# Splitting the turned score maxima of an attention kernel on GpSimd instead of VectorE

## The chip, the cores and the metric

The kernel runs on one core of one Trainium2 chip. The metric is the device time of one execution in microseconds (us). A change is judged by the median of several runs of both kernels on the same chip.

## The reference, cut to what matters

One layer of a transformer: causal attention with 16 heads of 8 numbers each, a layernorm, a mixture of 14 experts with the best two per token, and a second layernorm. x is 8 batches of 512 tokens of 128 numbers.

```python
scores = jnp.einsum('bnqd,bnkd->bnqk', Q, K) * scale
causal = jnp.tril(jnp.ones((Tv, Tv), dtype=bool))
scores = jnp.where(causal, scores, -jnp.inf)
attn = jax.nn.softmax(scores, axis=-1)
out = jnp.einsum('bnqk,bnkd->bnqd', attn, V)
...
x = _layernorm(x + attention(x));  x = _layernorm(x + experts(x))
```

The softmax needs, for each head and each query, a number near the row's maximum to subtract ahead of the exponential. The change concerns the way of these maxima.

## The kernel before, in words

Five engines run programs of their own, in the order in which they are written, and meet by semaphores only. There are 8 batches; each has 4 groups (c = 0 to 3) of 4 heads. A *step* (b, c) is one pass of every engine's body. It has ten slots, k = 0 to 9, one for each score bank of 128x512.

Each group's scores are made twice. First TensorE makes them with the queries on the partitions, in five units (lines 985 and 998), and VectorE reduces each unit to the negated maxima (reduce_unit, line 1349). This runs two groups ahead: in step (b, c) the units of the second group on are reduced, at slots 1, 3, 5, 7 and 9. After the fifth unit VectorE's split_maxima turns the group's maxima, 16 columns on 128 partitions, into rows: it casts them to bf16 (line 1374), takes the difference to the f32 number as a second bf16 (line 1376), and transposes both parts together in blocks of 32x32 (line 1382). In the next step, ahead of the exponential of slot 3 (M_AT = 3), ScalarE issues two small transfers (line 853) that put the two rows of parts into qst, the stacked queries. There the keys' rows of ones subtract the maximum when TensorE makes the scores for the second time, with the keys on the partitions (score_bank, line 951). That bank's head waits for the transfers at slot 0 of the group's own step.

ScalarE then takes the exponential of each bank (line 808), bank by bank, from two buffers: score_bank k waits for exponential k - 2. ScalarE also takes over the parts of q and k (line 820), the values (lines 830 and 832), and the rows of the first layernorm (line 842, slots 6 and 8 of c = 2).

GpSimd clears the upper triangle in the blocks that need it, with three instructions for each half p of a step (line 691): the first two wait for the fourth exponential of the half, the third for the fifth. Behind the masks of a half stand, in program order, the work that the step gives GpSimd: from batch 2 on, scatters of token rows to the experts' regions (line 751: two at (c, p) = (0, 1), one at (1, 0), one at (1, 1), two at (2, 0) and two at (2, 1); batch 7 has two, three and three, at (0, 1), (1, 0) and (1, 1)); the addition of the bias at (0, 0) (line 720); at (1, 1), ahead of the masks, the reciprocal spread of the layernorm (lines 669 to 675), which waits for VectorE's statistics at slot 8 of c = 1; and at the end of c = 2 the ids (lines 731 and 734). TensorE multiplies the masked probabilities with the values a step later (line 1037, slots 6 and 9).

After the eighth batch the experts run, tile by tile, and the second layernorm ends the kernel.

The lines that fix where the maxima are passed on are ScalarE's

```python
if k == M_AT and live(owner(b, c, "m")[0]):
    _, oc, n = owner(b, c, "m")
    act.wait_ge(S["m_turned"], n + 1)
```

where owner(b, c, "m") is the group after (b, c), and score_bank's wait for m_rows.

Of the kernel before, what the change touches and what calls it, by code (L numbers as in the profile page):

```python
# [5 lines left out]
ALU = mybir.AluOpType  # L6
ACT = mybir.ActivationFunctionType
AX = mybir.AxisListType
F32 = mybir.dt.float32
F32R = mybir.dt.float32r  # L10
BF16 = mybir.dt.bfloat16
# [3 lines left out]
def post_ln_attention_moe(nc, x, xT, WqT, bq, WkT, bk, WvT, bv, WoT, bo, gateT, w1, b1T, w2, b2, out):  # L15
# [12 lines left out]
    P = 128  # L28
# [3 lines left out]
    NG = H // 4  # L32
# [30 lines left out]
    with ExitStack() as ctx:  # L63
        def sb(name, shape, dt=F32):
            return ctx.enter_context(nc.sbuf_tensor(name, shape, dt))

        def sem(name):
# [42 lines left out]
        qst = sb("qst", [P, NG, 2, T], BF16)  # L110
        kst = sb("kst", [P, NG, 2, 2, T], BF16)
        vst = sb("vst", [P, NQ, H, 32])
        nmax = sb("nmax", [P, NG, 16])

        nmq = sb("nmq", [P, 2, 32], BF16)
        nmrows = sb("nmrows", [P, 2, 32], BF16)
        probs = sb("probs", [P, 2, 2, 5 * T])


# [99 lines left out]
            picks_ready picked stacked_act stacked_dve  # L219
            idents_ready masks_ready iota_ready const_ready scratch_src scratch_set   # L220
            st_zeroed xT_loaded xTv_loaded x_loaded xbo_ready
            q_parts k_parts q_left k_left q_stored k_stored m_high m_split m_turned
            m_rows st_filled exp_done s_filled s_reduced masked
            pv_first pv_filled rz_ready o_ready
            gate_loaded wo_loaded bias_means gate_centred w_turned w_turned_out wo_gated gate_folded bv_widened bo_folded lg_copied lg_link
# [31 lines left out]
        TWO = 2 * STRIP  # L257
# [45 lines left out]
        def live(b):  # L303

            return 0 <= b < B
# [13 lines left out]
        def ahead(b, c, n):  # L319

            return b + (c + n) // NG, (c + n) % NG
# [294 lines left out]
        def _(pool):  # L616
# [59 lines left out]

            def body(b, odd):
                for c in range(NG):
                    if live(b):
                        n = (b * NG + c) * NBANK  # L680
                        for p in range(2):
# [27 lines left out]
                        put_out(OUT_AHEAD, OUT_FIRST)  # L709
                    if c == 3 and b == B:  # L710
                        send(b - 1, 1 - odd, range(TOPK * NQ))

            def add_bias(b):

# [28 lines left out]
            def send(b, odd, these):  # L743

                if 0 in these:
                    pool.wait_ge(S["pos_ready"], b + 1)
                    pool.wait_ge(S["x1_ids"], TOPK * (b + 1))
                    pool.wait_ge(S["x1b_ready"], b + 1)
                for n in these:
                    k, i = n // NQ, n % NQ  # L750
                    pool.indirect_dma_start(
                        xs_dram, bass.IndirectOffsetOnAxis(pos[:, odd, k, i:i + 1], 0), x1s[odd][k][:, i, :], None,
                        bounds_check=DUMP - 1).then_inc(scattered[odd], 16)
# [43 lines left out]
        def _(act):  # L797
# [47 lines left out]
            def body(b, odd):  # L845
                for c in range(NG):
                    for k in range(NBANK):
                        if k == M_AT and live(owner(b, c, "m")[0]):

                            _, oc, n = owner(b, c, "m")  # L850
                            act.wait_ge(S["m_turned"], n + 1)
                            for part_of in range(2):
                                act.dma_start(qst[6 + part_of:P:64, oc, :, :].rearrange("h e (s r) -> h e s r", r=STRIP),
                                              nmrows[part_of:P:2, oc % 2, :]).then_inc(S["m_rows"], 16)
                        item = MISC.get((c, k - 1) if k else (c - 1, NBANK - 1))
                        if item in ("va", "vb") and live(owner(b, c, item)[0]):
                            keep_values(owner(b, c, item)[0], item, odd)
# [422 lines left out]
        def _(dve):  # L1280
# [18 lines left out]
            dve.wait_ge(S["scratch_src"], 3)  # L1299
            dve.tensor_copy(filler[:, 1, :], turned[:, 0:1].to_broadcast([P, 2 * T])).then_inc(S["scratch_src"], 1)  # L1300
            dve.memset(mean_w[:], 1.0 / D).then_inc(S["const_ready"], 1)
            for h in range(2):
                dve.memset(kst[64 * h:64 * h + 64, :, 1 - h, :, :], 0.0).then_inc(S["st_zeroed"], 1)

# [38 lines left out]
            def reduce_unit(b, c, u):  # L1343
                n = (b * NG + c) * NUNIT + u

                dve.wait_ge(S["s_filled"], 2 * n + 2)
                ps = ps_s[:, (c + u) % 2]
                for t, at in UNIT_PARTS[u]:
                    last = dve.tensor_reduce(nmax[:, c, 2 * t:2 * t + 2], ps[:, :, at:at + TWO * (t + 1)], AX.X,  # L1349
                                             ALU.max, negate=True)  # L1350
                last.then_inc(S["s_reduced"], 1)

# [14 lines left out]
                    dve.wait_ge(S["o_ready"], n + 1)  # L1367
                    dve.transpose(onT_sb[:], o_sb[:].rearrange("p n w -> p (n w)")).then_inc(drained["on"], 1)

            def split_maxima(b, c):  # L1370
                n = b * NG + c
                dve.wait_ge(S["s_reduced"], NUNIT * (n + 1))
                split = nmq[:, c % 2, :].rearrange("p (s two) -> p two s", two=2)
                dve.tensor_copy(split[:, 0, :], nmax[:, c, :]).then_inc(S["m_high"], 1)
                dve.wait_ge(S["m_high"], n + 1)
                dve.tensor_tensor(split[:, 1, :], nmax[:, c, :], split[:, 0, :], ALU.subtract
                                  ).then_inc(S["m_split"], 1)
                dve.wait_ge(S["m_split"], n + 1)
                if not (n < 2):

                    dve.wait_ge(S["m_rows"], 32 * (n - 1))
                dve.transpose(nmrows[:, c % 2, :], nmq[:, c % 2, :]).then_inc(S["m_turned"], 1)

            def last_ids():

# [240 lines left out]
            def body(b, odd):  # L1626
                for c in range(NG):
# [4 lines left out]
                    for k in range(NBANK):  # L1632
                        if k in UNIT_AT and live(sb_):
                            reduce_unit(sb_, sc_, UNIT_AT[k])
                            if UNIT_AT[k] == NUNIT - 1:
                                split_maxima(sb_, sc_)
                        if k == OT_AT and live(ahead(b, c, -2)[0]):
                            normalise(*ahead(b, c, -2))
                        if (b, c) == (0, 2) and k - 1 in FOLD_AT:
# [115 lines left out]
```

## Time and profile before

| | |
|---|---|
| median of 3 runs | 485.88 us (484.51 to 488.03) |
| the profiled execution | 485.67 us |
| its span, first to last instruction | 483.9 us |
| mean granted TensorE clock | 0.967 of full |
| busy: TensorE, VectorE, ScalarE, GpSimd | 83%, 80%, 68%, 57% of the span |

In the trace PE is TensorE, PEld its weight loads, DVE VectorE, ACT ScalarE, POOL GpSimd, and ACTq the queue from which ScalarE issues transfers. L853 is line 853 of the kernel. A bracket behind a row gives the engine's idle time ahead of it and who ended it. Attention takes the span up to about 325 us, 38 us a batch in the steady part; the experts and the end take the rest.

### The profile page before, as it was taken

Reading aid. Unit: us, or ns where it says so; the run is one execution under the profiler, and the core shown is the slowest. Engines: PE = TensorE matmul, PEld = TensorE weight load, DVE = VectorE, ACT = ScalarE, POOL = GpSimd, SP = SyncE. Lnnn points to the kernel's source line nnn. Section 1 sums busy time; section 2 is a strip of 40 time slices with the busy share of each in tenths; the row PEclk is TensorE's granted clock in tenths of the full one; section 3 lists DMA queues with packets and bytes.
Section 4 is the critical chain, followed back from the end, with each engine's and each line's share of the span. In section 5 each row is a group of like instructions: output and inputs, shape, how many; then the busy total and the mean of one; then the engine's idle time right before and its main releaser. Section 6 shows DMA issues by size and latency. Waiting matters only on the chain.

```text
span 483.9 us, 20536 instructions
## 1 busy us (share of the span) xinstructions
PE 401.4 (83%) x8282; PEld 263.8 (55%) x8282; DVE 386.6 (80%) x1042; ACT 326.7 (68%) x778; POOL 277.0 (57%) x443
## 2 busy tenths in 40 slices
PE   7688998999899889989989889889589888984870
PEld 2354555455455446445545445347488777884760
DVE  7788788999999998999999999877877665640291
ACT  5176776876876876777777666685689887870055
POOL 7023243345835844746646664785777777777173
PEclk9999999999999999999999999999889999997995
DMA  6547487644444444355364232024344333320663
GB/s 200 173 128 231 126 283 218 188 147 146 129 152 132 144 149 146 115 159 167 90 188 149 81 109 62 27 75 112 108 131 116 102 98 91 86 80 27 216 198 108
DMA packets 77501, 65.18 MB, mean 135 GB/s; under 512 B 12102, under 2 KB 71757, under 8 KB 77408
## 3 DMA queue, kind: packets, MB, share of 16 engines
q1 hardware_dynamic: 68240, 55.01, 38.2%
q0 software_dynamic: 4512, 8.54, 5.5%
q8 instruction: 66, 1.08, 1.0%
q10 hardware_dynamic: 4656, 0.34, 0.7%
q14 instruction: 27, 0.22, 0.2%
HBM read 36.88 MB, written 25.46 MB: 129 GB/s over the span
## 4 chain that ended last, share of the span: by engine, by line
DVE 41%; PE 22%; DMA 10%; issue 9%; ACT 6%; POOL 6%; SPq 4%; ACTq 1%; DVEq 0%; POOLq 0%
DVE nmax L1349 23%; PE psum L951 7%; PE psum L1037 5%; POOL o_dram L759 4%; DMA o_dram<-probs,xs 3%; ACT probs L808 3%; PE psum L985 3%; DVE ov L1358 3%; DMA experts<-o_dram 3%; DMA xs<-xs_dram 3%; PE psum L1192 2%; PE psum L1209 2%; DMA qst<-nmrows 2%; SPq L421 1%; ACT xr L940 1%
## 5 line engine op out<-in xcount | busy, mean ns | idle before, releaser
L808 ACT ACTIVATE probs<-psum 128x512 f32<-128x512 f32 x320 | 182.9, 598 | 72.8 <-PE psum L951 62.4
L1349 DVE TENSOR_REDUCE nmax<-psum 128x2 f32<-128x1024 f32 (+7 forms) x256 | 180.8, 746 | 15.9 <-PE psum L998 15.6
L691 POOL TENSOR_SCALAR_AFFINE_SELECT probs<-probs 128x512 f32<-128x512 f32 x186 | 85.0, 485 | 114.7 <-ACT probs L808 113.5
L951 PE MATMUL psum<-qst,kst 128*32 128x512 bf16 (+3 forms) x2048 | 121.1, 304 | 11.8 <-ACT probs L808 8.9
L985 PE MATMUL psum<-kst,qst 128*32 128x512 bf16 (+7 forms) x2048 | 98.7, 288 | 6.4 <-DVE nmax L1349 4.4
L759 POOL DMA_INDIRECT o_dram<-probs,xs x77 | 78.2, 1015 | 27.1 <-issue 18.4
L1037 PE MATMUL psum<-probs,vst 128*32 128x512 f32 (+3 forms) x1024 | 81.1, 437 | 0.0
L951 PEld LDWEIGHTS psum<-qst,kst 128*32 128x32 bf16 x2048 | 44.6, 96 | 64.5 <-ACT probs L808 42.4
L998 PE MATMUL psum<-bmask,bident 128*32 128x64 bf16 (+2 forms) x1280 | 65.4, 199 | 0.0
L985 PEld LDWEIGHTS psum<-kst,qst 128*32 128x32 bf16 x2048 | 46.4, 97 | 27.4 <-DVE nmax L1349 9.8
L998 PEld LDWEIGHTS psum<-bmask,bident 128*32 128x32 bf16 x1280 | 34.8, 98 | 13.5
L1037 PEld LDWEIGHTS psum<-probs,vst 128*32 128x32 f32 x1024 | 27.5, 111 | 16.1 <-issue 13.0
L940 ACT ACTIVATE xr<-xr,fin_off,fin_rs 128x128 f32<-128x128 f32 x32 | 12.6, 480 | 32.0 <-POOL fin_off L787 32.0
L906 ACT ACTIVATE xsT<-psum 128x128 f32<-128x128 f32 x77 | 21.2, 275 | 16.8 <-PE psum L1184 14.4
L1184 PE MATMUL psum<-ident,xs 128*128 128x128 f32 x77 | 23.3, 302 | 11.1 <-DMA xs<-xs_dram 10.3
L914 ACT ACTIVATE hT_sb<-psum,w_cur 128x128 f32<-128x128 f32 x80 | 25.0, 364 | 3.4 <-PE psum L1192 3.2
L1209 PE MATMUL psum<-w_cur,hT_sb 128*128 128x128 f32 x160 | 25.0, 280 | 2.1 <-DVE probs L1582 2.1
L1592 DVE COPY w_cur<-experts 128x642 f32 x40 | 21.3, 538 | 6.1 <-DVE probs L1582 1.5
L926 ACT ACTIVATE probs<-ident,gw 128x128 f32<-128x128 f32 x64 | 25.6, 399 | 0.0
L1192 PE MATMUL psum<-xsT,w_cur 128*128 128x128 f32 x160 | 25.0, 280 | 0.0
L914 ACT ACTIVATE hT_sb<-psum,kst 128x128 f32<-128x128 f32 x74 | 23.1, 364 | 2.7 <-PE psum L1192 2.4
L820 ACT ACTIVATE k<-psum,bk_sb 128x512 bf16<-128x512 f32 x24 | 16.4, 682 | 12.5 <-issue 9.2
(220 smaller groups left out, 667.8 us busy)
## 6 DMA issues: line engine op xcount, KB each, us to landing
kst<-dk SPq DMA_DIRECT2D x62, 128.0 KB, 3.2
qst<-dq SPq DMA_DIRECT2D x31, 256.0 KB, 3.3
xs<-xs_dram SPq DMA_DIRECT2D x77, 66.0 KB, 1.9
experts<-o_dram SPq DMA_DIRECT2D x7, 512.0 KB, 4.3
dk<-k SPq DMA_DIRECT2D x7, 384.0 KB, 2.8
dq<-q SPq DMA_DIRECT2D x7, 384.0 KB
xT_sb<-in_xT SPq DMA_DIRECT2D x8, 256.0 KB, 3.4
xTv_sb<-in_xT SPq DMA_DIRECT2D x8, 256.0 KB, 4.8
```

Source lines behind the costliest of these rows:

```text
L691: pool.affine_select(out=view, in_=view, compare_op=ALU.is_ge, fill=0.0, base=0, pattern=[[0, view.shape[1]], [1, P]], channel_multiplier= ...
L759: pool.indirect_dma_start(o_dram, bass.IndirectOffsetOnAxis(xs[:, u, D:D + 1].bitcast(I32), 0), y_sb[:, u, :], None, bounds_check=TOPK * N ...
L808: act.activation(probs[:, c % 2, p, kk * T:(kk + 1) * T], ps_t[:, k % 2, :], ACT.Exp, scale=SCALE).then_inc(S["exp_done"], 1)
L914: last = act.activation(hT_sb[:, j % RING, P * ch:P * ch + P], psum[:, 2 + j % 2, P * ch:P * ch + P], ACT.Gelu, bias=expert(j)[:, B1_AT + ...
L926: act.activation(diag[:, q, k, i, :], ident[:], ACT.Copy, scale=gw[:, 4 + k, q * NQ + i:q * NQ + i + 1]).then_inc(S["diag_ready"], 1)
L951: last = pe.matmul(out[32 * g:32 * g + 32], stationary[:, 32 * g:32 * g + 32], moving, skip_group_check=True, **flags)
L985: pe.matmul(bank[32 * g:32 * g + 32, at:at + w], qst[:, c, e, first:first + STRIP], kst[:, c, h, e, 0:w], start=(at == 0), stop=False, ski ...
L998: last = pe.matmul(diag_blocks[32 * g:32 * g + 32], bident[:, 0:STRIP], bmask[:, 0:len(UNIT_PARTS[u]), 0:masked], start=False, stop=True, ...
L1037: last = pe.matmul(ps_o[32 * g:32 * g + 32, P * j:T], vst[:, j, 4 * c + g, :], probs[:, c % 2, g // 2, at:at + w], start=(j == 0), stop=(j ...
L1192: last = pe.matmul(psum[:, 2 + first % 2, P * ch:P * ch + P], expert(first)[:, P * ch:P * ch + P], xsT[:, first % RING, :], start=True, st ...
L1209: last = pe.matmul(y_bank(second), hT_sb[:, second % RING, P * ch:P * ch + P], expert(second)[:, W2_AT + P * ch:W2_AT + P * ch + D], start ...
L1349: last = dve.tensor_reduce(nmax[:, c, 2 * t:2 * t + 2], ps[:, :, at:at + TWO * (t + 1)], AX.X, ALU.max, negate=True)
```

## The change

VectorE only turns the maxima, in f32: the reductions write them into every second column of a tile whose other columns are set to zero once, and the transpose takes 32 columns of it to nmt. GpSimd makes both bf16 parts from the turned tile, at the head of its step, for the group after the step's own. ScalarE's transfers wait for GpSimd's second part, and both read the even partitions of nmrows, one part each.

```diff
-        nmax = sb("nmax", [P, NG, 16])
-        nmq = sb("nmq", [P, 2, 32], BF16)
-        nmrows = sb("nmrows", [P, 2, 32], BF16)
+        nmax = sb("nmax", [P, NG, 16, 2])
+        nmt = sb("nmt", [P, 2, 32])
+        nmrows = sb("nmrows", [P, 2, 2, 32], BF16)
...
             def body(b, odd):                                   # GpSimd
                 for c in range(NG):
+                    if live(ahead(b, c, 1)[0]):
+                        split_maxima(*ahead(b, c, 1))
                     if live(b):
...
+            def split_maxima(b, c):
+                n = b * NG + c
+                pool.wait_ge(S["m_turned"], n + 1)
+                if not (n < 2):
+                    pool.wait_ge(S["m_rows"], 32 * (n - 1))
+                rows = nmrows[:, c % 2]
+                pool.tensor_copy(rows[:, 0, :], nmt[:, c % 2, :]).then_inc(S["m_split"], 1)
+                pool.wait_ge(S["m_split"], 2 * n + 1)
+                pool.tensor_tensor(rows[:, 1, :], nmt[:, c % 2, :], rows[:, 0, :], ALU.subtract
+                                   ).then_inc(S["m_split"], 1)
...
-                            act.wait_ge(S["m_turned"], n + 1)    # ScalarE
+                            act.wait_ge(S["m_split"], 2 * (n + 1))
                             for part_of in range(2):
                                 act.dma_start(qst[6 + part_of:P:64, oc, :, :].rearrange("h e (s r) -> h e s r", r=STRIP),
-                                              nmrows[part_of:P:2, oc % 2, :]).then_inc(S["m_rows"], 16)
+                                              nmrows[0:P:2, oc % 2, part_of, :]).then_inc(S["m_rows"], 16)
...
+            dve.memset(nmax[:], 0.0)                            # VectorE, prologue
...
-                    last = dve.tensor_reduce(nmax[:, c, 2 * t:2 * t + 2], ps[:, :, at:at + TWO * (t + 1)], AX.X,
+                    last = dve.tensor_reduce(nmax[:, c, 2 * t:2 * t + 2, 0], ps[:, :, at:at + TWO * (t + 1)], AX.X,
...
-            def split_maxima(b, c):
+            def turn_maxima(b, c):
                 n = b * NG + c
                 dve.wait_ge(S["s_reduced"], NUNIT * (n + 1))
-                split = nmq[:, c % 2, :].rearrange("p (s two) -> p two s", two=2)
-                dve.tensor_copy(split[:, 0, :], nmax[:, c, :]).then_inc(S["m_high"], 1)
-                dve.wait_ge(S["m_high"], n + 1)
-                dve.tensor_tensor(split[:, 1, :], nmax[:, c, :], split[:, 0, :], ALU.subtract
-                                  ).then_inc(S["m_split"], 1)
-                dve.wait_ge(S["m_split"], n + 1)
                 if not (n < 2):
-                    dve.wait_ge(S["m_rows"], 32 * (n - 1))
-                dve.transpose(nmrows[:, c % 2, :], nmq[:, c % 2, :]).then_inc(S["m_turned"], 1)
+                    dve.wait_ge(S["m_split"], 2 * (n - 1))
+                dve.transpose(nmt[:, c % 2, :], nmax[:, c, :, :].rearrange("p s two -> p (s two)")
+                              ).then_inc(S["m_turned"], 1)
```

## Rows read from the trace of the kernel before

**Rows 1.** The page's head.

```profile
span 483.9 us, 20536 instructions
```

**Rows 2.** Busy time in one steady batch: PE, PEld, DVE, ACT, POOL, clock, DMA.

```profile
230.00:268.00 38.00, 34.07 (x920) 19.34 (x916) 36.31 (x94) 27.93 (x56) 22.45 (x40) 1.00 0.45 136
```

**Rows 3.** The chain that ended last, by line, 226 to 266 us.

```profile
by line: DVE nmax L1349 47.6%; issue 7.8%; PE psum L951 5.9%; PE psum L1037 5.4%; DVE ov L1358 5.1%; PE psum L985 2.7%; DVE o_sb L1362 2.4%; ACT probs L808 2.1%; DVE rz L1360 2.0%; DVE tmp L1471 1.9%; DVE hot_first L1480 1.8%; DVE nmq L1376
```

**Rows 4.** VectorE's timeline at the end of (5, 2): start, length, instruction.

```profile
243.07 0.18 DVE L1374 CAST nmq<-nmax 128x16 bf16<-128x16 f32 x1
243.28 0.18 DVE L1376 TENSOR_TENSOR nmq<-nmax,nmq 128x16 bf16<-128x16 f32 x1
243.49 0.21 DVE L1382 STREAM_TRANSPOSE nmrows<-nmq 128x32 bf16<-128x32 bf16 x1
```

**Rows 5.** GpSimd's timeline in batch 5.

```profile
224.94 0.98 POOL L751 DMA_INDIRECT xs_dram<-x_odd_first,pos  x1 [0.30 <-issue]
...
233.08 0.22 POOL L669 TENSOR_SCALAR vpe<-mv 128x4 f32<-128x4 f32 x1 [3.67 <-DVE mv L1417]
...
236.41 1.10 POOL L751 DMA_INDIRECT xs_dram<-x_odd_first,pos  x1 [0.18 <-issue]
...
241.32 1.40 POOL L691 TENSOR_SCALAR_AFFINE_SELECT probs<-probs 128x512 f32<-128x512 f32 x3
...
245.58 0.26 POOL L734 TENSOR_SCALAR slot<-slot 128x8 f32<-128x8 f32 x1
...
250.55 1.35 POOL L691 TENSOR_SCALAR_AFFINE_SELECT probs<-probs 128x512 f32<-128x512 f32 x3 [3.29 <-ACT probs L808]
```

**Rows 6.** ScalarE's timeline in batch 5: issues of the maxima, one exponential.

```profile
215.26 1.06 ACTq L853 DMA_DIRECT2D qst<-nmrows  x2
...
225.12 0.52 ACTq L853 DMA_DIRECT2D qst<-nmrows  x1
...
234.50 1.06 ACTq L853 DMA_DIRECT2D qst<-nmrows  x2
...
240.98 0.58 ACT L808 ACTIVATE probs<-psum 128x512 f32<-128x512 f32 x1
...
243.74 1.12 ACTq L853 DMA_DIRECT2D qst<-nmrows  x2
...
253.31 1.06 ACTq L853 DMA_DIRECT2D qst<-nmrows  x2
```

**Rows 7.** Groups of GpSimd instructions by shape: busy, mean ns of one.

```profile
L720 POOL TENSOR_TENSOR xbo<-xb,bo_bc 128x512 f32<-128x512 f32 x7 | 9.0, 1279 | 0.0
...
L734 POOL TENSOR_SCALAR slot<-slot 128x8 f32<-128x8 f32 x7 | 1.8, 258 | 0.6
...
L731 POOL CAST x_even_first<-slot 128x4 int32<-128x4 f32 x4 | 0.8, 194 | 0.0
```

**Rows 8.** TensorE's idle times in its timeline, and one stretch's clock.

```profile
228.47 0.69 PE L951 MATMUL psum<-wo_sb,onT_sb 128*32 128x142 f32 x16 [0.66 <-DVE y L1432]
...
236.26 0.40 PE L951 MATMUL psum<-qst,kst 128*32 128x512 bf16 x4 [0.59 <-ACT probs L808]
...
246.13 0.40 PE L951 MATMUL psum<-k,nident 128*32 128x512 bf16 x4 [1.35 <-ACT k L820]
...
21.58 0.40 PE L951 MATMUL psum<-k,nident 128*32 128x512 bf16 x4 [2.44 <-ACT k L820]
...
22.00:24.00 2.00, 1.81 (x48) 1.05 (x44) 1.29 (x2) 1.25 (x2) 0.00 (x0) 0.57 0.63 208
```

**Rows 9.** Timelines of ScalarE and GpSimd in batches 1 and 7.

```profile
74.06 0.51 ACTq L853 DMA_DIRECT2D qst<-nmrows  x1
...
82.60 1.06 ACTq L853 DMA_DIRECT2D qst<-nmrows  x2
...
300.93 0.52 ACTq L853 DMA_DIRECT2D qst<-nmrows  x1
...
308.98 0.22 POOL L669 TENSOR_SCALAR vpe<-mv 128x4 f32<-128x4 f32 x1 [1.22 <-DVE mv L1417]
...
310.33 1.06 ACTq L853 DMA_DIRECT2D qst<-nmrows  x2
...
315.00 0.98 POOL L751 DMA_INDIRECT xs_dram<-x_odd_second,pos  x1 [0.30 <-issue]
```

More of the change, by code:

```diff
@@ L221, in post_ln_attention_moe @@
             st_zeroed xT_loaded xTv_loaded x_loaded xbo_ready
-            q_parts k_parts q_left k_left q_stored k_stored m_high m_split m_turned
+            q_parts k_parts q_left k_left q_stored k_stored m_split m_turned
             m_rows st_filled exp_done s_filled s_reduced masked
@@ L1635, in body @@
                             if UNIT_AT[k] == NUNIT - 1:
-                                split_maxima(sb_, sc_)
+                                turn_maxima(sb_, sc_)
                         if k == OT_AT and live(ahead(b, c, -2)[0]):
```

## The prediction

> **What bounds the kernel now.** I began with the page (one core, span 483.9 us of 485.67 for the profiled execution [rows 1]), then cut the span by batch. In the steady batches VectorE is busy 36.3 of 38.0 us, TensorE 34.1, ScalarE 27.9 and GpSimd 22.5, TensorE at full clock [rows 2]. The chain that ended last runs through VectorE's reductions of the maxima for 47.6% of a steady batch, and through its other lines for much of the rest [rows 3]. So VectorE is first in line, with TensorE 2 us behind it. On that view alone, taking work off VectorE is worth time. The question is what the work meets on GpSimd, so I read the order in which each engine reaches it: VectorE's own timeline [rows 4], GpSimd's [rows 5] and ScalarE's [rows 6] over the same batch (the sixth, b = 5).
>
> **What it takes off VectorE.** Cast, difference and turn start at 243.07, 243.28 and 243.49 [rows 4], so two steps of 0.21 us go, 0.42 us a group and 13.4 us in 32 groups. The turn becomes f32 instead of bf16 on the same 32 columns; nothing in the trace prices that exactly. One bound is today's 0.21, the other twice that, as for twice the bytes; I take the lower, since both turns move 32 elements. The reductions still write two numbers, only apart; nothing. One memset of 128 columns is added in the prologue, where VectorE has gaps; nothing.
>
> **What it puts on GpSimd.** Two operations on 128x32 a group. Between a GpSimd operation of 8 columns (258 ns) and one of 512 with two inputs (1279 ns) [rows 7], a straight line puts 32 columns at 0.31 us; without slope it is 0.2 to 0.26. With the links between them I take 0.6 us for the pair from the moment GpSimd is free, 0.5 to 0.8 as bounds. Here GpSimd's small operations take about what VectorE's do.
>
> The Trainium skill (GPSIMD Engine Reference, section "Performance versus the Vector engine") speaks against such a move: it calls GpSimd the wrong place for ordinary elementwise work and VectorE roughly twice as fast. By that the pair would take twice VectorE's 0.18 us each, with links some 0.8 us, and the sum below would rise by 0.2 at each of 15 late splits, 3 us. These rows do not show the factor at so few columns; nothing below rests on it.
>
> **Where it stands in GpSimd's queue.** This is the point that decides. ScalarE issues the two transfers of a group's maxima ahead of the fourth exponential of a step (c, 3), and everything of ScalarE behind them waits. Today they wait for VectorE's turn of the step before. After the change they wait for GpSimd, and GpSimd splits only at the head of its step c, that is behind the masks of step c-1 and behind whatever follows those: the scatters, the reciprocal spread, the ids. In batch 5 ScalarE issues at 225.12, 234.50, 243.74 and 253.31 [rows 6]. GpSimd is free for the split at 225.92 (end of the second scatter), 237.51 (end of the scatter behind the reciprocal spread), 245.84 (end of the ids) and 251.90 [rows 5]. With the split it is late by 1.4, 3.6 and 2.7 us at three steps of four, and in time at the fourth. Behind the held issue stand the step's exponentials; TensorE's score banks, two ahead at most, wait for those, and VectorE's reductions for TensorE's units. The transfers themselves have cover: TensorE needs them at the head of the next step, seven exponentials on, and those are held with them. GpSimd's own new wait, for the turn, holds only its next masks; its wait for the rows' transfers and VectorE's for the split before last are two groups old and cost nothing.
>
> These delays don't simply add up, because GpSimd's next masks wait for exponentials that are now later. I follow the loop from one split to the next, with today's distances:
> - c = 0 to 1: from the issue at 215.26 to GpSimd free at 225.92 are 10.66, with the split 11.3; today 9.86. Price 1.4.
> - c = 1 to 2: from the issue at 225.12 to the start of the reciprocal spread at 233.08 are 7.96. That path goes through TensorE and VectorE, and 0.66 of it is TensorE waiting for a late VectorE [rows 8], which by then will have caught up: 7.3. From there to GpSimd free are 4.43, the split 0.6: 12.3; today 9.38. Price 2.9 (2.5 with a further 0.4 of VectorE's lag gone, 3.6 with nothing gained).
> - c = 2 to 3: the last exponential ends 241.56, 7.06 after the issue; a last mask piece of 0.5; from the end of that mask (242.72) to 245.84 two scatters and the ids, 3.12; the split: 11.3; today 9.24. Price 2.1.
> - c = 3 to 0: GpSimd is ready before ScalarE; 9.57 as today.
>
> That is 6.4 us a batch (5.7 to 7.7 with those ends and the split at 0.5 and 0.8), in a loop that GpSimd sets: what VectorE gives back, 1.7 us a batch, is no longer on the path. The cover that the split would have needed, 9.4 us of a step, is used up by masks that come at its end and by scatters of 1 us each behind them.
>
> **TensorE's clock.** In the third and fourth step TensorE has 0.59 and 1.35 us of idle now, and gets 2.9 and 2.1 more: about 3.5 us each. An idle time of 1.35 leaves the granted clock at full. One of 2.44 us at 21.58 is followed by a mean of 0.57 in 22 to 24, so by the lower of the two levels (1.2 GHz) for most of it [rows 8]. I expect the lower level for part of the time behind these two waits. Of 3 us at half clock 1.5 us are lost; behind the third step's wait ScalarE's two layernorm pieces cover most of it, behind the fourth's nothing does. Bounds 0 and 2.3 us a batch; I take 1.0, since part of the low stretch will fall into the wait itself.
>
> **The sum.** Scatters run in batches 2 to 7, the reciprocal spread and ids from batch 1 on.
> - Batches 2 to 6: 5 x (6.4 + 1.0) = 37.0.
> - Batch 1, no scatters: the loop c = 1 to 2 less the scatter (1.27) is 11.0 against 8.54 there (74.06 to 82.60) [rows 9]: 2.4.
> - Batch 7: c = 0 to 1 0.8. In c = 1 three scatters stand behind the first mask and three behind the second. From the issue at 300.93 to the spread at 308.98 are 8.05, less 0.7; from there to the end of the last scatter at 315.98 are 7.0; the split 0.6: 15.0 against 9.40 [rows 9], 5.6. Of the 6.4 I take 5.5, as GpSimd is late there already.
> - Before batch 1 GpSimd is idle most of the time and VectorE's 0.42 counts: at most 3.4 in eight groups, I take 1.0 back.
>
> 37.0 + 2.4 + 5.5 - 1.0 = 43.9, on the profiled execution's 485.67: 529.6. The median of the runs is 0.2 us higher; 530. With the low ends (28.5 + 1.5 + 4.5 - 3.4) it is 517, with the high ones (50 + 3 + 7.5) 546; the ends for batches 1 and 7 are in the proportion of the loop's own.
>
> **The rivals.**
> *Absorbed.* TensorE has two score banks filled ahead and VectorE two units, and today's chain is bound by VectorE; each batch would then pay only its largest hold, 3.6 less the 0.7 of TensorE's wait for VectorE, and catch up in the fourth step. That gives 5 x 2.9 + 2.4 + 5.5 - 1.0 = 21: 507. For it speaks that TensorE has 4 us of idle a batch; against it that the masks and scatters behind each hold start later too.
> *Clock.* The lower level covers the third loop's TensorE part as well, and follows the 1.4 us hold of the second step: 4 us a batch instead of 1.0, 15 more: 545.
> *In time (the other side).* If GpSimd finishes its split before ScalarE's issue, nothing waits and VectorE's 13.4 us count for the 70% of a batch in which it is the chain: about 476. The point from which this decides is GpSimd's free time less than 0.6 us ahead of ScalarE's issue; it holds at c = 0 only, and in batch 0.
> *It does not do what it says.* A turn of twice the time would return half of VectorE's gain; with GpSimd setting the pace that changes nothing.
>
> **How the numbers follow.** Forecast (517 to 546) 0.70, absorbed (500 to 513) 0.12, clock (540 to 560) 0.12, in time 0.04, holds and gains cancelling within 1% 0.02. One per cent, 4.9 us, is about what a measurement of this kernel can tell from no change; its three runs lie within 3.5 us. The range reaches into both neighbours, 507 to 548. Faster 0.04, same 0.02, slower 0.94.
>
> **What would show it.** ScalarE's issue of the maxima should begin within 0.2 us of the end of GpSimd's difference at c = 1, 2 and 3 of every batch from 2 on, some 12.3, 11.3, 9.6 and 11.3 us apart; ScalarE's idle time there should name GpSimd; VectorE's share should fall from 95% to about 78% of a batch of 45 us; TensorE's windows should show a granted clock below 1.00 behind the holds. In batch 7 the issue at c = 2 should stand 15 us behind the one before. Wrong would be: issues still 9.2 to 9.9 us apart, or a split of far over 0.8 us, or scatters that no longer precede it.

## The result, and the profile after

| | before | after |
|---|---|---|
| median of the runs | 487.47 us (10 runs) | 542.83 us (10 runs, 539.84 to 545.13) |
| ratio | | 1.1133 [1.1094, 1.1172] |
| the profiled execution, its span | 485.67, 483.9 us | 543.57, 541.8 us |
| mean granted TensorE clock | 0.967 | 0.913 |

The changed kernel is 11% slower; 530 us was predicted, with a range of 507 to 548. The chain that ended last, by line, over one steady batch of the kernel after (247 to 295 us), answers to [rows 3]:

```profile
by line: issue 14.8%; PE psum L966 14.3%; PE psum L1052 13.3%; ACT probs L823 11.4%; PE psum L1000 9.4%; ACTq L868 7.5%; POOL probs L693 7.5%; POOL xs_dram L766 7.4%; DVE nmax L1365 2.7%; ACT q L835 2.6%; PE psum L1013 1.8%; POOL nmrows L72
```

VectorE's reductions went from 47.6% of the chain to 2.7%. TensorE's products and ScalarE's exponentials lead the chain, and GpSimd's masks (L693) and scatters (L766) and ScalarE's issue of the maxima (ACTq L868) stand there now, which the old chain's longest shares did not hold. The work that the change took off VectorE is no longer what the kernel waits for.

GpSimd's timeline at three of the four splits of that batch, answering to [rows 5]:

```profile
256.78 0.97 POOL L766 DMA_INDIRECT xs_dram<-x_odd_first,pos  x1 [0.30 <-issue]
257.75 0.22 POOL L723 CAST nmrows<-nmt 128x32 bf16<-128x32 f32 x1
258.06 0.24 POOL L725 TENSOR_TENSOR nmrows<-nmt,nmrows 128x32 bf16<-128x32 f32 x1
...
268.78 1.10 POOL L766 DMA_INDIRECT xs_dram<-x_odd_first,pos  x1 [0.18 <-issue]
269.90 0.22 POOL L723 CAST nmrows<-nmt 128x32 bf16<-128x32 f32 x1
270.20 0.24 POOL L725 TENSOR_TENSOR nmrows<-nmt,nmrows 128x32 bf16<-128x32 f32 x1
...
283.11 0.26 POOL L749 TENSOR_SCALAR slot<-slot 128x8 f32<-128x8 f32 x1
283.43 0.21 POOL L723 CAST nmrows<-nmt 128x32 bf16<-128x32 f32 x1
283.73 0.24 POOL L725 TENSOR_TENSOR nmrows<-nmt,nmrows 128x32 bf16<-128x32 f32 x1
```

ScalarE's timeline at the issues, answering to [rows 6]:

```profile
258.33 1.06 ACTq L868 DMA_DIRECT2D qst<-nmrows  x2
...
270.48 1.06 ACTq L868 DMA_DIRECT2D qst<-nmrows  x2
271.59 1.09 ACT L823 ACTIVATE probs<-psum 128x512 f32<-128x512 f32 x2 [4.14 <-issue]
...
284.00 1.08 ACTq L868 DMA_DIRECT2D qst<-nmrows  x2
285.12 0.60 ACT L823 ACTIVATE probs<-psum 128x512 f32<-128x512 f32 x1 [3.27 <-issue]
```

Read the two together. The difference ends at 258.30, 270.44 and 283.97, and ScalarE issues at 258.33, 270.48 and 284.00, 0.03 to 0.04 us behind it each time. Ahead of each split stands the scatter or the ids, and no idle time. The exponentials behind the held issue show 4.14 and 3.27 us of idle, 1.06 to 1.08 of which is the issue itself. The bracket says "issue" and not GpSimd: the instruction that waited is the issue of a transfer, which is no busy instruction, so the releaser has to be read from the other engine's timeline.

TensorE's clock, in windows of the kernel after that run from one issue to the next, and four of 1 us. The columns are those of [rows 2]:

```profile
247.09:258.33 11.24, 10.66 (x304) 6.40 (x296) 10.00 (x22) 8.43 (x18) 6.53 (x11) 1.00 0.59 179
258.33:270.48 12.15, 7.95 (x223) 4.47 (x216) 10.49 (x29) 5.65 (x10) 6.94 (x14) 1.00 0.34 100
270.48:284.00 13.52, 10.39 (x208) 5.30 (x208) 8.18 (x21) 7.58 (x15) 7.75 (x15) 0.75 0.27 84
284.00:294.72 10.72, 8.36 (x192) 4.64 (x196) 5.84 (x16) 6.68 (x13) 3.18 (x8) 0.84 0.33 100
247.09:294.72 47.63, 37.36 (x920) 20.82 (x916) 34.51 (x85) 28.34 (x56) 24.39 (x48) 0.89 0.38 114
...
271.00:272.00 1.00, 0.00 (x0) 0.00 (x0) 0.00 (x0) 0.41 (x1) 0.00 (x0) 0.50 0.04 4
...
276.00:277.00 1.00, 1.00 (x25) 0.70 (x20) 0.00 (x0) 0.52 (x1) 0.07 (x1) 0.50 0.20 68
277.00:278.00 1.00, 1.00 (x42) 0.88 (x37) 0.51 (x1) 0.32 (x2) 0.00 (x0) 0.80 0.00 0
...
288.00:289.00 1.00, 1.00 (x8) 0.17 (x4) 1.00 (x4) 0.68 (x2) 0.00 (x0) 0.50 0.53 169
```

The batch takes 47.63 us against 38.00 in [rows 2]. VectorE's busy time fell by 1.8 us, from 36.31 to 34.51, and it is now 72% of a batch instead of 95% (78% of 45 us was predicted). The granted clock is full in the first two loops and 0.75 and 0.84 in the last two; the 1-us windows show it at 0.50 (1.2 GHz of 2.4), at 271 us while TensorE stands idle, at 276 and 288 us while it works without a break. TensorE's timeline of the same stretch shows the wait ahead of it and a product at the lower level:

```profile
261.55 1.03 PE L1052 MATMUL psum<-probs,vst 128*32 128x512 f32 x8
...
272.24 0.62 PE L966 MATMUL psum<-qst,kst 128*32 128x512 bf16 x4 [4.22 <-ACT probs L823]
274.08 1.93 PE L1052 MATMUL psum<-probs,vst 128*32 128x512 f32 x8
...
286.35 0.40 PE L966 MATMUL psum<-k,nident 128*32 128x512 bf16 x4 [3.72 <-ACT k L835]
```

Eight products with the values, of the same shape, take 1.03 us ahead of the wait and 1.93 behind it. TensorE's longest idle of this place was 1.35 us in [rows 8].

### The profile page after: what moved, and what is told of

Read it like the earlier page. It is cut to its first block, busy times and chain, and to the rows that moved or that the text cites. A ratio compares the mean times of both kernels' runs of the same rounds, so it can differ in the third digit from the quotient of the medians.

```text
span 541.8 us, 20567 instructions
## 1 busy us (share of the span) xinstructions
PE 419.5 (77%) x8282; PEld 272.3 (50%) x8282; DVE 372.5 (69%) x979; ACT 328.0 (61%) x778; POOL 292.9 (54%) x507
## 3 DMA queue, kind: packets, MB, share of 16 engines
q8 instruction: 66, 1.08, 0.9%
## 4 chain that ended last, share of the span: by engine, by line
PE 34%; POOL 17%; issue 14%; ACT 11%; DMA 8%; DVE 6%; ACTq 5%; SPq 3%; POOLq 0%; DVEq 0%
PE psum L966 11%; PE psum L1052 10%; ACT probs L823 7%; PE psum L1000 6%; ACTq L868 5%; POOL xs_dram L766 4%; POOL o_dram L774 4%; POOL probs L693 4%; DVE nmax L1365 3%; DMA o_dram<-probs,xs 3%; DMA xs<-xs_dram 3%; DMA experts<-o_dram 3%; PE psum L1207 2%; PE psum L1224 2%; ACT q L835 2%
## 5 line engine op out<-in xcount | busy, mean ns | idle before, releaser
L966 PE MATMUL psum<-qst,kst 128*32 128x512 bf16 (+3 forms) x2048 | 125.9, 316 | 48.8 <-ACT probs L823 45.8
L693 POOL TENSOR_SCALAR_AFFINE_SELECT probs<-probs 128x512 f32<-128x512 f32 x186 | 85.5, 485 | 140.1 <-ACT probs L823 139.3
L1000 PE MATMUL psum<-kst,qst 128*32 128x512 bf16 (+7 forms) x2048 | 106.2, 305 | 3.7 <-DVE nmax L1365 2.4
L966 PEld LDWEIGHTS psum<-qst,kst 128*32 128x32 bf16 x2048 | 46.4, 100 | 106.4 <-ACT probs L823 80.4
L1052 PE MATMUL psum<-probs,vst 128*32 128x512 f32 (+3 forms) x1024 | 89.8, 473 | 0.0
L1013 PE MATMUL psum<-bmask,bident 128*32 128x64 bf16 (+2 forms) x1280 | 67.5, 206 | 0.0
L1000 PEld LDWEIGHTS psum<-kst,qst 128*32 128x32 bf16 x2048 | 50.4, 103 | 24.3 <-issue 6.4
L1013 PEld LDWEIGHTS psum<-bmask,bident 128*32 128x32 bf16 x1280 | 36.3, 102 | 16.4 <-issue 2.8
L1199 PE MATMUL psum<-ident,xs 128*128 128x128 f32 x77 | 23.5, 306 | 11.3 <-DMA xs<-xs_dram 9.9
```

The source lines that it names most:

```text
L693: pool.affine_select(out=view, in_=view, compare_op=ALU.is_ge, fill=0.0, base=0, pattern=[[0, view.shape[1]], [1, P]], channel_multiplier= ...
L966: last = pe.matmul(out[32 * g:32 * g + 32], stationary[:, 32 * g:32 * g + 32], moving, skip_group_check=True, **flags)
L1000: pe.matmul(bank[32 * g:32 * g + 32, at:at + w], qst[:, c, e, first:first + STRIP], kst[:, c, h, e, 0:w], start=(at == 0), stop=False, ski ...
L1013: last = pe.matmul(diag_blocks[32 * g:32 * g + 32], bident[:, 0:STRIP], bmask[:, 0:len(UNIT_PARTS[u]), 0:masked], start=False, stop=True, ...
L1052: last = pe.matmul(ps_o[32 * g:32 * g + 32, P * j:T], vst[:, j, 4 * c + g, :], probs[:, c % 2, g // 2, at:at + w], start=(j == 0), stop=(j ...
```

## The experiments

My theory from here on: ScalarE's in-order queue waits for a split that stands last in GpSimd's queue, and the waits drop TensorE's clock on top. Its rivals: the split's own cost or the f32 layout; VectorE's or TensorE's own pace; the clock as an effect without a price. All kernels compute the whole reference; in four of them an engine does work on top that the result doesn't need (the second to the fifth). Each ratio is against the kernel before, run on the same chip. "After" is the changed kernel, at 542.83; a difference to it can be off by some 0.6 us, as the kernel before measured 486.91 to 487.47 beside the runs that are compared.

**1. The f32 turn alone.** VectorE makes the two parts itself, behind its f32 turn.

```diff
-                    if live(ahead(b, c, 1)[0]):                  # GpSimd
-                        split_maxima(*ahead(b, c, 1))
...
+                dve.tensor_copy(rows[:, 0, :], nmt[:, c % 2, :]).then_inc(S["m_split"], 1)
+                dve.wait_ge(S["m_split"], 2 * n + 1)
+                dve.tensor_tensor(rows[:, 1, :], nmt[:, c % 2, :], rows[:, 0, :], ALU.subtract
+                                  ).then_inc(S["m_split"], 1)
```

> VectorE turns the maxima in f32 as in the change, but makes the two bf16 parts itself behind the turn; GpSimd splits nothing. Queue theory (the loss is the place of the split in GpSimd's queue): the time is that of the kernel before, 485 to 490 us, since VectorE again does a cast, a difference and a turn, of 0.18, 0.18 and 0.21 us on a few more columns. Rival (the loss lies in the f32 turn, the spread columns or the added memset on VectorE): 500 us or more. A late start of about 1 us from the prologue may show in either.

Measured 487.67, ratio 1.0007 [0.9984, 1.0031]. The layout, the f32 turn, the prologue's memset and the even partitions cost nothing that can be measured; all of the loss comes with the split's move to GpSimd. Whether it is the split's place there or its length is the matter of runs 2, 6 and 7. One split in VectorE's timeline of this kernel:

```profile
243.90 0.21 DVE L1390 STREAM_TRANSPOSE nmt<-nmax 128x32 f32<-128x32 f32 x1
244.15 0.18 DVE L1396 CAST nmrows<-nmt 128x32 bf16<-128x32 f32 x1
244.36 0.19 DVE L1398 TENSOR_TENSOR nmrows<-nmt,nmrows 128x32 bf16<-128x32 f32 x1
```

The f32 turn takes the 0.21 us of the bf16 one in [rows 4]: the lower bound was the right one. The same pair is 0.18 and 0.19 us here and 0.22 and 0.24 on GpSimd. Against the rule that I weighed in the prediction, the Trainium skill's (GPSIMD Engine Reference, section "3. Performance versus the Vector engine"), the trace shows a factor of 1.2 to 1.3 at this size, not two.

**2. GpSimd splits twice.** The pair on GpSimd is issued twice, and everyone waits for the second.

```diff
+                for again in range(2):
+                    at = 4 * n + 2 * again
+                    if again:
+                        pool.wait_ge(S["m_split"], at)
+                    pool.tensor_copy(rows[:, 0, :], nmt[:, c % 2, :]).then_inc(S["m_split"], 1)
...
-                            act.wait_ge(S["m_split"], 2 * (n + 1))
+                            act.wait_ge(S["m_split"], 4 * (n + 1))
```

> GpSimd makes the pair twice for each group, so its split takes 1.1 us instead of 0.56. Queue theory: three splits of a batch from batch 2 on stand in the loop that sets the pace, so 16 or 17 splits with 0.56 us each come on top, 9 us: about 552 us, a few more if the clock stays low longer. Rival (GpSimd's time is hidden and the loss is elsewhere): no change, 543 us.

Measured 558.22, ratio 1.1475 [1.144, 1.1509]: 15.4 us over after, where I had expected some 9. The profiled execution is the fastest of the five (555.25, 11.7 over that of after), so its trace has less to explain. Issues at 157.52, 169.37, 182.12, 196.40 and 207.10 are 11.85, 12.75, 14.28 and 10.70 apart: 0.6, 0.6 and 0.8 more in the three loops in which GpSimd is late, nothing in the fourth. The 0.6 of the first two loops bears the theory out, and all five batches have it within 0.1. The third loop does not: it is 13.24, 14.28, 13.48, 12.88 and 14.27 us long in the five, against 13.30 to 13.61 in after, and it is longest where its clock is lowest (two of the windows below). So the five batches together, from 108.58 to 353.87, cost 6.8 us more and not 9. The other four executions show a lower granted clock (0.906 to 0.914 against 0.924) and take longer. What I missed was the early part: 4.7 us more by the issue of (2, 0). Half of it stands in one step of batch 1, whose clock is no longer full (the first window below):

```profile
88.69:99.34 10.65, 8.89 (x180) 4.58 (x184) 6.42 (x17) 7.58 (x15) 4.22 (x13) 0.84 0.39 105
182.12:196.40 14.28, 10.76 (x208) 5.43 (x208) 8.66 (x20) 7.58 (x15) 8.20 (x17) 0.76 0.25 76
280.98:293.86 12.88, 9.31 (x208) 4.68 (x208) 8.44 (x20) 7.59 (x15) 8.19 (x17) 0.87 0.28 85
```

After's own window for the step of batch 1 is 8.33 us long, at clock 1.00. So 0.6 us on GpSimd became 2.3 there.

**3. VectorE keeps its old pair.** The changed kernel, with VectorE's cast and difference put back into a tile that nobody reads.

```diff
+                old = nmq[:, c % 2, :].rearrange("p (s two) -> p two s", two=2)
+                dve.tensor_copy(old[:, 0, :], nmax[:, c, :, 0]).then_inc(S["m_high"], 1)
+                dve.tensor_tensor(old[:, 1, :], nmax[:, c, :, 0], old[:, 0, :], ALU.subtract
+                                  ).then_inc(S["m_low"], 1)
```

> The change, and VectorE still does its old cast and difference ahead of the turn, into a tile that nobody reads: VectorE's gain of 0.42 us a group is taken back. Queue theory: VectorE is not on the path from batch 2 on, at c = 1 to 3 the turn is done long before GpSimd comes to it; only the start and batches 0 and 1 may lose 0.4 us a step: 543 to 547 us. Rival (VectorE is still first in line, its gain is in the 543): 13 us more, 556 us.

Measured 545.43, ratio 1.1178 [1.114, 1.1217]; 2.6 over after. The issue of (2, 0) is 3.2 us later (107.04 against 103.86), and from there nothing is added: the batch from 250.05 to 297.69 is 47.64 against 47.63, with 36.33 us of VectorE in it instead of 34.51. From batch 2 on VectorE's relief is worth nothing, as predicted. Ahead of it, it is worth more than the 1.0 us that I took; 1.5 of the 3.2 are again the low clock in that step of batch 1 (9.81 us long, at 0.83).

**4 and 5. TensorE kept busy in the waits.** Twelve products of 512 columns that nobody reads, ahead of one score bank in the third and fourth step of a batch, where TensorE would wait. In the first version both stand ahead of slot 5:

```diff
                         if k == 5 and c >= 2 and 1 <= b and live(sb_):
+                            pe.wait_ge(S["s_reduced"], (sb_ * NG + sc_) * NUNIT + 1)
+                            for _ in range(12):
+                                pe.matmul(ps_s[:, sc_ % 2, 0, :], filler[:, 0, 0:P], filler[:, 0, 0:T],
...
```

> The change, and TensorE runs 12 products of 512 columns (2.6 us at full clock, zeros, into a score half that is free) ahead of the sixth score bank of steps c = 2 and 3 from batch 1 on, so within the time in which it waits for the held exponentials. If the low clock behind the holds is the rest of the loss, the distances of the issues c = 2 to 3 and 3 to 0 fall from 13.5 and 10.7 us to about 11.3 and 9.6, and five batches give back 3.3 us each: about 527 us, and the clock is near 1.00. If the excess has another cause, the products only come on top or are hidden: 543 to 550 us.

Measured 544.72, ratio 1.1179 [1.1144, 1.1213]: no gain as a whole, but a split verdict. Below are the windows of the third and the fourth loop, and then TensorE's timeline in the fourth:

```profile
276.11:287.14 11.03, 9.51 (x215) 4.76 (x213) 8.19 (x19) 7.45 (x15) 7.77 (x15) 1.00 0.34 98
287.14:300.82 13.68, 11.32 (x204) 5.41 (x208) 6.54 (x18) 6.56 (x13) 3.16 (x8) 0.88 0.25 78
```

```profile
289.49 0.40 PE L966 MATMUL psum<-k,nident 128*32 128x512 bf16 x4 [3.43 <-ACT k L835]
289.82 4.45 PE L1134 MATMUL psum<-filler 128*128 128x512 bf16 x12
```

The third loop fell from 13.52 to 11.03 with its clock at 1.00. In the fourth the products stood behind k's subtraction, which itself waits for ScalarE, so they ran behind the wait instead of in it, 4.45 us of them at the lower level, and the loop grew from 10.72 to 13.68. I had overlooked that instruction. The second version moves those of the fourth step ahead of it:

```diff
-                        if k == 5 and c >= 2 and 1 <= b and live(sb_):
+                        if k == 5 and c == 2 and 1 <= b and live(sb_):
...
+                        if k == 4 and c == 3 and 1 <= b and live(sb_):
...
```

> As the run before with TensorE's 12 products at c = 2, but at c = 3 they now stand ahead of the subtraction of k's first part, which itself waits for the held ScalarE: in the run before the products of c = 3 came after the wait, at the lower clock, and took 4.45 us, so they made the step longer while the distance c = 2 to 3 had fallen to 11.0 us. If the low clock is the rest of the loss: distances c = 2 to 3 of 11.0 and 3 to 0 of 9.6 to 10, the sum of a batch 44 to 45 us instead of 47.6, five batches 13 to 18 us less: 525 to 530 us, clock 0.96 or more. Otherwise 540 us or more.

Measured 524.46, ratio 1.0757 [1.0707, 1.0807]: 18.4 us less than after, with 24 more products a batch. Its windows from issue to issue:

```profile
236.75:248.00 11.25, 10.67 (x304) 6.40 (x296) 10.01 (x22) 8.44 (x18) 6.54 (x11) 1.00 0.55 164
248.00:260.15 12.15, 9.02 (x226) 5.09 (x224) 10.46 (x29) 5.65 (x10) 6.96 (x14) 1.00 0.43 125
260.15:271.20 11.05, 9.89 (x217) 5.05 (x217) 8.20 (x19) 7.46 (x15) 7.80 (x15) 1.00 0.32 91
271.20:280.39 9.19, 8.98 (x202) 4.75 (x204) 6.54 (x18) 6.58 (x13) 3.17 (x8) 1.00 0.39 123
```

The clock is full in all four. The first two loops are as in after; the third is 2.5 us shorter and the fourth 1.5. This parts the loss in two: the batch of 43.64 us without the low clock is 5.6 over the 38.05 of before (from the issue at 215.26 to that at 253.31, [rows 6]), and the clock makes the other 4.0 of after's 47.63.

**6. The split ahead of the scatters.** GpSimd splits the group two ahead behind the masks of a step's second half, before the scatters and the ids.

```diff
-                    if live(ahead(b, c, 1)[0]):                  # head of the step
-                        split_maxima(*ahead(b, c, 1))
...
+                            if p == 1 and live(ahead(b, c, 2)[0]):   # behind the masks
+                                split_maxima(*ahead(b, c, 2))
```

> GpSimd splits behind the masks of a step's second half, ahead of the scatters and the ids, instead of at the head of the next step. Queue theory: at c = 0 to 1 nothing is held (9.9 us, as before the change), c = 1 to 2 keeps the reciprocal spread and the masks in its loop but loses the scatter (12.15 less 1.3: 10.9 us), c = 2 to 3 loses two scatters and the ids and then waits for the turn (9.8 to 10 us), 3 to 0 9.6: 40 to 41 us a batch, 7 less than the change, and batch 7 gives 3.8 us more back: 500 to 508 us; with less of the low clock, as the holds are shorter. If the scatters do not matter and the split itself or its wait for VectorE holds the steps, 535 to 545 us.

Measured 501.19, ratio 1.0265 [1.0215, 1.0314]: 42 of the 55 us come back by moving two instructions in one queue. What is left is one late split a batch, the one behind the reciprocal spread, in the timelines of GpSimd, ScalarE and TensorE:

```profile
166.34 1.41 POOL L691 TENSOR_SCALAR_AFFINE_SELECT probs<-probs 128x512 f32<-128x512 f32 x3
167.71 0.21 POOL L725 CAST nmrows<-nmt 128x32 bf16<-128x32 f32 x1
168.00 0.25 POOL L727 TENSOR_TENSOR nmrows<-nmt,nmrows 128x32 bf16<-128x32 f32 x1
...
168.28 1.06 ACTq L870 DMA_DIRECT2D qst<-nmrows  x2
...
170.04 0.40 PE L968 MATMUL psum<-qst,kst 128*32 128x512 bf16 x4 [2.88 <-ACT probs L825]
```

The issue again follows the difference by 0.03 us, and TensorE waits 2.88 us; the window behind it, 168.28 to 177.84, has a clock of 0.82. The shown batch, 146.52 to 187.18, takes 40.66 us.

**7. The issue three exponentials later.** GpSimd stays as in the change; ScalarE issues at slot 6.

```diff
-        M_AT = 3
+        M_AT = 6
```

> The change, and ScalarE issues the maxima's transfers ahead of the seventh exponential of the step instead of the fourth, some 3 us later. Queue theory: GpSimd's split, late by 1.4, 3.6 and 2.7 us at the fourth, is late only at c = 2 by less than 1 us, and in batch 7 by 3; the pace goes back to VectorE, now 0.42 us a group shorter: 478 to 490 us. If the later transfers come too late for the next step's first score bank, which they reach some 3 us after their issue, TensorE waits for them at each step: 500 us or more. If the holds are not the loss, 540 us.

Measured 488.21, ratio 1.0032 [0.9994, 1.007]: all of the loss is gone. The steady batch is 37.78 us (161.96 to 199.74) at clock 1.00. Two places keep the run from gaining: in batch 7, where three scatters stand behind each mask, ScalarE is still idle for 4.35 us, its issue of 1.08 in it, and in batch 1 TensorE waits for the transfer itself. The first two lines are this kernel's, the third is that of the kernel before for the same place in batch 1:

```profile
71.94 1.04 PE L966 MATMUL psum<-qst,kst 128*32 128x512 bf16 x8 [3.61 <-DMA qst<-nmrows]
...
315.61 0.60 ACT L823 ACTIVATE probs<-psum 128x512 f32<-128x512 f32 x1 [4.35 <-issue]
...
71.08 0.62 PE L951 MATMUL psum<-qst,kst 128*32 128x512 bf16 x8 [0.18 <-DMA qst<-nmrows]
```

In before that wait is 0.18 us. The transfer is as slow there: the chains of the two kernels, in order of time, have it with these lines (before, then this run):

```profile
63.31 7.73 DMA qst<-nmrows
...
63.75 8.14 DMA qst<-nmrows
```

So the earlier issue covers these 8 us and the later one does not. The DMA share is 0.89 from 69 to 72 us in this run, and 1.08 in before.

**8. Both moves together.** The edits of 6 and 7.

> Split ahead of the scatters, and issue at the seventh exponential. Queue theory: nothing is held any more, also not in batch 7, and VectorE's 0.42 us a group count where it sets the pace: 70% of 13.4 us, 9 us less than before the change: 474 to 482 us. If VectorE's gain is taken up by TensorE, which is 2 us a batch behind it, 483 to 488 us; if the transfers land too late, 495 us or more.

Measured 482.85, ratio 0.9886 [0.9845, 0.9927]: faster than before by 1.1%, with an interval clear of 1, and short of what I expected. The steady batch is 37.71 us (158.41 to 196.12), with 36.25 of VectorE, though two operations a group are gone. Some of VectorE's operations have become longer (its timeline, and GpSimd's masks in the same stretch):

```profile
163.91 0.68 DVE L1495 SCALAR_TENSOR_TENSOR lg<-hot_first,lg 128x56 f32<-128x56 f32 x1
...
171.90 0.61 DVE L1506 TENSOR_TENSOR dm<-top 128x4 f32<-128x4 f32 x1
...
163.83 1.39 POOL L691 TENSOR_SCALAR_AFFINE_SELECT probs<-probs 128x512 f32<-128x512 f32 x3
...
171.86 1.35 POOL L691 TENSOR_SCALAR_AFFINE_SELECT probs<-probs 128x512 f32<-128x512 f32 x3 [0.92 <-ACT probs L825]
```

Over 152 to 266 us lg's mean goes from 298 to 676 ns against before, dm's from 154 to 614, tmp's (lg less top) from 372 to 545, hot_second's from 206 to 490, o_sb's from 316 to 414, hotb's from 216 to 324; hot_first's falls from 805 to 455. With their counts that is some 1.6 us a batch, nearly the whole of VectorE's 1.7. The reductions, which read PSUM, stay the same (1206 and 1207 ns).

**9. Control: the kernel before with the issue at slot 6.**

> The kernel before, with the issue of the maxima at the seventh exponential as the only edit: the control for the run with both moved (0.9886 of before). If the moved split is what gains there, this run is the kernel before within 1%, 484 to 490 us. If the later issue alone gains (ScalarE's issue time of 1.06 us lies better there), it is 481 to 484 us; if the later transfers cost, above 490.

Measured 486.21, ratio 0.9956 [0.9918, 0.9993]. The later issue alone is worth at most a few us there; by the medians, more than half of run 8's gain needs the split on GpSimd, though the two intervals overlap at their ends (0.9918 to 0.9927).

**10 and 11. The collisions.** VectorE's choice of the best experts, of which the longer operations of 8 are a part, is put at other slots, in the kernel before (10) and in both moves (11).

```diff
-        TOP_AT = {(2, 4): (0,), (2, 6): (1,), (2, 8): (2,), (3, 1): (3,), (3, 2): (4,), (3, 4): (5,), (3, 6): (6,)}
+        TOP_AT = {(2, 5): (0,), (2, 6): (1,), (2, 9): (2,), (3, 1): (3,), (3, 2): (4,), (3, 4): (5,), (3, 8): (6,)}
```

> The kernel before, with three pieces of VectorE's top-two work at other slots, (2,4) to (2,5), (2,8) to (2,9) and (3,6) to (3,8). In the trace of before, VectorE's operations with two tensors of SBUF last longer where a mask of GpSimd begins beside them (0.81 against 0.21 us for hot_first at 241.30, mask from 241.32). If such collisions cost VectorE time on the path, it gets 0.6 to 0.9 us a batch back in six batches: 482 to 485 us, and hot_first falls to 0.2 to 0.3 us. If they are off the path or the moved pieces meet other masks: 486 to 490 us.

> Split ahead of the scatters, issue at the seventh exponential, and the three pieces moved as in the run beside. In the run with both moved VectorE's gain of 1.7 us a batch returns only 0.3: its first product for the top two, the scaled difference and the last difference last 0.87, 0.68 and 0.61 us instead of 0.40, 0.30 and 0.15, each beside the beginning of a mask. If these collisions took the gain, this run gains 1 to 1.3 us a batch more: 474 to 479 us. If TensorE is what binds by then: 481 to 485 us.

In the kernel before: 487.54, ratio 1.0006 [0.9979, 1.0033], a miss. hot_first fell from 805 to 205 ns, but tmp rose from 372 to 457 and others with it. With both moves: 478.73, ratio 0.9814 [0.9785, 0.9843], the fastest of all and 4.1 us under run 8. Its windows:

```profile
157.91:195.03 37.12, 34.09 (x916) 19.16 (x916) 35.32 (x85) 27.96 (x56) 24.37 (x48) 1.00 0.47 147
```

VectorE is busy 0.9 us less a batch than in run 8, and the batch is 0.6 shorter; dm fell to 358 ns and lg to 300, while hot_first (706) and hotb (531) collide with masks now. Not all of the 4.1 us is that: in batch 1 the wait for the transfers was 1.85 us here and 2.83 in run 8, where the clock fell behind it, and that step took 2.5 us longer. Whether that step is due to the moved slots or to the run was not tried. VectorE is the busiest engine again (95% of a batch, TensorE 92%), now with 1.0 us less to do than before.

## Why the prediction came out as it did

Where the 57.9 us between the two profiled executions lie, read from ScalarE's issues:

| term | predicted | measured | from the issues |
|---|---|---|---|
| start, and up to (2, 0) | 2.4 - 1.0 = 1.4 | 3.1 | 103.86 against 100.80 |
| batches 2 to 6 | 37.0 | 47.8 | (7, 0) at 342.35 against 291.48, less 3.1 |
| batch 7 | 5.5 | 5.8 | (7, 2) at 366.95 against 310.33, less 50.9 |
| the rest | 0 | 1.3 | the end, 57.9 later |

- *Where it stands in GpSimd's queue.* Right. The three late steps and the one in time are as told, with the issue 0.03 to 0.04 us behind the difference. The loops without the low clock (run 5) are 11.25, 12.15, 11.05 and 9.19 us; predicted were 11.3, 12.3, 11.3 and 9.57. They add 5.6 us a batch instead of 6.4, so this term was slightly too large; 5.6 is just under its low end of 5.7.
- *Batches 1 and 7.* Right: 10.93 us from (1, 1) to (1, 2) for 11.0, and 14.69 to (7, 2) for 15.0.
- *The pair on GpSimd.* 0.22 and 0.24 us, 0.55 to 0.60 from free to done in the rows above; 0.6 was taken.
- *The f32 turn, the memset, the spread columns.* Nothing, by run 1.
- *VectorE's relief.* Off the path from batch 2 on, by run 3. The 1.0 us taken for the early batches was too little; run 3 shows 3.2, part of it by the clock. Yet the kernel after reaches (2, 0) later than I said: its start is 1.3 us later already (first issue at 20.37 against 19.08). 1.1 of that is there already when VectorE's first reductions begin, at 14.08 against 12.97. They begin at 13.07 to 14.27 in the experiments, latest in run 9, which has nothing of the change, so the execution alone can make these 1.1 us, and I lay none of them on the change.
- *TensorE's clock.* This is the term that was mis-sized: 1.0 us a batch taken, with 2.3 as the upper end, and 4.0 measured by runs 4 and 5, 20 us in five batches. I assumed about 3 us at the lower level, part of it inside the wait, and took the third step's wait as covered by ScalarE's layernorm pieces. The rows show TensorE at work from 272.24 to 277 and beyond at 1.2 GHz, and the third loop lost 2.5 us, more than the fourth with 1.5. The pieces gave no cover, as the exponentials behind them wait for TensorE's banks, which were slow too.
- *The rivals.* The clock rival had the right price, 4 us a batch, and so the better number: 545 against the measured 542.8. It had one place of two right: the third loop, but not the second step, where the windows show full clock; the fourth loop made up for it. *Absorbed* is out: nothing is caught up in the fourth loop. *In time* came true only in experiments: runs 7, 8 and 11 put the split ahead of the issue, and the time went back to before's and below. My price for it, 476, is close to run 11's 478.7, but with VectorE's operations moved besides. *It does not do what it says* is excluded by run 1.

So the forecast's mechanism held, and its size was 13 us short. Between the profiled executions it was 14: in the five batches the clock took 15 us more than its term and the loops 4 less, and the start, batch 7 and the rest make up the other 3. That the time still lies within the range is in part luck: the clock's 4.0 us is outside its own bounds (0 to 2.3) and the loops' 5.6 outside theirs (5.7 to 7.7), in opposite directions.

## What to carry to other kernels

Work moved to an engine with time to spare takes its place in that engine's queue: compare, step by step, when the queue reaches it with when the consumer asks for it, before counting what the giver saves. Two instructions of 0.2 us cost 11% at the end of GpSimd's queue; placed ahead of the scatters, with the consumer's issue three slots later and VectorE's small work moved aside, the same two gained 1.9%. Price a new wait of a matrix engine with the slow stretch behind it, not with the idle time alone.

## What the hardware showed beyond what I expected

**The low clock outlasts the wait.** After a wait of 4.22 us, in which the granted clock had fallen to 0.50 by 271 us, TensorE worked back to back for over 5 us before the window of 277 to 278 showed 0.80. After one of 3.72 us the clock was still 1.00 in 286 to 287, and 0.50 from 288 to 291. So these two waits cost 2.5 and 1.5 us on top of their own length (run 5). The Trainium skill (TensorE: Matmul & The Clock Gate, section "HAM oscillation — how this bites in real kernels") describes a kernel that pays this for every tile, because a wait for data recurs in each; the trace agrees, with two low stretches in each of batches 2 to 6 that cost 4.0 us together.

**VectorE's small operations lengthen beside GpSimd's masks.** An operation with two inputs in SBUF that starts beside the first piece of a mask can be held until about the end of that piece: dm takes 0.61 us instead of 0.15, lg 0.68 instead of 0.30. Of the three pieces of dm's mask in run 8, the first takes 0.64 us and the others 0.41 each. For dm, the piece runs from 171.86 to 172.50 and the operation from 171.90 to 172.51. The Trainium skill (SBUF — State Buffer, section "Who interferes with whom") says that a VectorE instruction with two SBUF inputs contends with a GpSimd instruction that reads SBUF, that the ports which they share are an exclusive lock, and that the order of issue decides who is blocked. The trace agrees with a hold to the end of one piece, and in that the reductions from PSUM did not change. Which of the two came first the recorded starts do not always tell: one tmp of run 8 is recorded 0.15 us ahead of its mask (159.87 and 160.02) and is 0.87 us long all the same, and in run 11 hot_second, recorded 0.01 us behind a mask (168.80 and 168.79), keeps its 0.21 us while the mask's first piece takes 0.72. That these collisions took most of run 8's gain is supported by run 11, not settled: run 10 shows that the same move gives nothing where other collisions take their place.

**A small transfer can be late where the DMA engines are busy.** ScalarE's two transfers, issued three slots later, let TensorE wait 1.8 to 3.6 us at one place in batch 1 in four kernels (runs 7, 8, 9 and 11), at a DMA share of 0.89 or more, and nowhere else in the steps from 30 to 330 us. There the second of the two, 4 KB, took 6.4 to 8.1 us from its issue in these runs, and 7.73 in before, where the earlier issue hid all but 0.18. That the other traffic makes it slow there was not tried.
